# Expert 0's weights in two column halves, moved steps around the attention, and query forms made from the split query

## The chip, the cores and the metric

The program runs on the 8 NeuronCores of one Trainium2 chip. Each core computes one sequence of the batch by itself (512 tokens of 128 values); nothing is exchanged. The metric is the device time of the slowest core, in microseconds (us).

## What is computed

A block of three residual steps: half a mixture of experts, a linear attention with second-order features, half a mixture again, with the same weights in both mixtures.

```python
x = x + 0.5 * ffn(layernorm(x))
x = x + attn(layernorm(x))
x = x + 0.5 * ffn(layernorm(x))

def attn(x, gamma, w_q, w_kv, w_out):        # 8 heads of 16
    n = rms_norm(x, gamma)
    q, (k, v) = heads(n @ w_q) * 16 ** -0.5, heads(n @ w_kv)
    q, k = taylor(q), taylor(k)              # [1, x, x_i x_j / sqrt(2)]
    kv_state = einsum('bhnd,bhne->bhde', k, v)
    den = einsum('bhnd,bhd->bhn', q, sum of k over n)
    out = einsum('bhnd,bhde->bhne', q, kv_state) / max(den, 1e-5)
    return out @ w_out

def ffn(x, gate_w, gate_b, w1, b1, w2, b2):  # 8 experts, top 2
    probs = softmax(x @ gate_w.T + gate_b)
    gate = probs where in the top 2, else 0
    y_e = relu(x @ w1[e] + b1[e]) @ w2[e] + b2[e]
    return sum over e of gate[:, e] * y_e
```

x is (8, 512, 128), w1 (8, 128, 512), w2 (8, 512, 128), w_q (128, 128), w_kv (128, 256), all float32.

## The kernel before

The program is written engine by engine, each with a list of instructions of its own that runs in order; semaphores join the lists.

**Products.** TensorE (PE) multiplies in a rounded 32-bit form (fp32r). To keep float32's precision each operand is split into a high part (rounded by ScalarE, ACT) and a low part (the rest, subtracted by VectorE, DVE, or by GpSimd, POOL), and a product becomes three: high x high, high x low, low x high (`three`, L774).

**The mixture** (`ffn`; FFN1 and FFN2) computes all 8 experts for all tokens, in 32 units. `mm1` (L779) makes 128 hidden columns for 512 tokens, or two times 128 for 256 tokens, in a bank of `z`; ACT rounds them with the ReLU (`round_h`), DVE subtracts (`split_h`); `mm2` (L804), three units later (LAG), multiplies with w2 into `y`. DVE multiplies each finished block by its gate (`gate_y`), POOL adds it up. The banks of z are used again after two or three units (`z_bank`). `misc` (L1056) on PE and `before_split`, `after_split` on DVE put the other steps at given units.

**Weights.** Parts 2e and 2e + 1 are w1 and w2 of expert e. Part 0 is loaded by ACT's queue, the others by SP's. PE multiplies w1 with `less_last` (`project_weights`, L899; plain float32, which runs as two passes per matmul), for experts 0 and 1 with the bias b1 added by products with `b1_col`; ACT and DVE split the result. Expert e's projection stands at unit PROJECT_UNIT[e] of FFN1, expert 2's behind unit 2's mm1. For experts 2 to 7, b1 is transposed by PE (`transpose_bias`) and split by ACT (`round_bias`, L596) and DVE (L1459), and two small DMAs of SP (`place_bias`, L413) write its parts into row 127 of w1h and w1l. SP's list is, in short:

```python
load_part(2); load_part(1); load_part(3)
place_bias(0)          # waits for b1_hi
place_bias(1)          # waits for b1_lo
for e in (2, 3, 4):
    load_part(2 * e); load_part(2 * e + 1)
```

`keep_busy(n)` (L1098) is n filler products on PE.

**The attention.** Tokens come in two halves (g = 0, 1) of two chunks of 128. `keys_values(g)` (L949) makes keys and values, ACT copies them (`copy_kv`, `place_kv`), DVE and POOL make the key features (`key_features` L1315, `key_pairs` L547, both into `phk`, a part of `stage`), `sum_keys` (L983) sums them over tokens; `transpose_kv` (L996), `place_kvA` (ACT) and `place_kvB` (DVE) lay the state out. The features of the queries are squares of linear forms: 10 groups of 128 forms for each half, made from the normalized tokens with the widened weights `wu_h`, `wu_l`, three products each (`query_forms(g, p)` makes two groups, L967), and squared by ACT (`square`, L690). `heads_den` and `heads_out` (L1024, L1034) multiply features and state, DVE inverts and divides, `project(g)` (L1039) multiplies with w_out, DVE adds that to x (`add_attention`); statistics, POOL's power (`inverse_deviation`, L468) and the normalization lead to FFN2, whose first 8 units are of half 0. Half 1's attention, from heads_den(1) on, runs within FFN2's first units; its normalized tokens are transposed at unit 7.

## Time and profile before

| | |
|---|---|
| median of 3 runs | 146.63 us (146.49 to 146.76) |
| the profiled execution | 146.29 us; span of its slowest core 144.2 us |
| spans of the 8 cores | 143.4 to 144.2 us |
| granted TensorE clock | 1.00 on every core |
| busy: PE, DVE, ACT, POOL | 95%, 70%, 49%, 33% of the span |

The profile is of one execution, on its slowest core, core 0. L12 is line 12 of the kernel. In a timeline each line has start and duration in us, engine and line, the operation, output<-input with shapes, and how many such instructions follow each other; a bracket at the end has the engine's idle time before it and what ended that. PE's products are pipelined: a duration includes the way through the array, and what a product costs is the distance from its start to the next one's. SPq and ACTq are the DMA queues of those engines.

### The profile page before, as it was taken

To read this page: it belongs to the slowest core of one execution; us is meant where nothing else is said; L and a number is where in the kernel's file an instruction comes from. 1 tells how busy PE (TensorE), PEld (TensorE's weight loads), DVE (VectorE), ACT (ScalarE), POOL (GpSimd) and SP (SyncE) were. 2 spreads that over 40 slices of the span, in tenths; PEclk is the share of its full clock that TensorE was granted. 3 is DMA by queue.
4 is the path that set the end of the run, shared out by engine and by line. 5 is a ranking of instruction groups with operands and counts; after the bars stand their busy time and mean duration, and the time that the engine had idled before them with its cause. 6 is when DMAs were issued, how large, how long until landed. Compare 5 with 4: busy or idle time off the path is not lost.

```text
span 144.2 us, 2865 instructions; the slowest of 8 cores (143.4 to 144.2 us)
## 1 busy us (share of the span) xinstructions
PE 137.7 (95%) x1038; PEld 117.5 (81%) x1038; DVE 100.6 (70%) x256; ACT 69.9 (49%) x141; POOL 47.8 (33%) x73
## 2 busy tenths in 40 slices
PE   6999999999999999998899999999799999999992
PEld 6687977777789999987778678689799998788991
DVE  2649996575876866976794655997599747557482
ACT  3146648776764654353665164163434544343410
POOL 7507223346296394349340010001222014032130
DMA  3569897282010251230000000005000056300102
GB/s 110 108 180 232 211 293 198 29 170 60 0 41 9 36 62 41 41 36 0 0 5 0 0 5 2 5 2 57 16 5 0 5 88 106 102 15 22 36 0 73
DMA packets 10119, 8.65 MB, mean 60 GB/s; under 512 B 1458, under 2 KB 8306, under 8 KB 10106
## 3 DMA queue, kind: packets, MB, share of 16 engines
q1 hardware_dynamic: 9962, 8.22, 25.9%
q10 hardware_dynamic: 144, 0.26, 0.5%
q8 instruction: 8, 0.13, 0.4%
q14 instruction: 5, 0.04, 0.1%
HBM read 8.16 MB, written 0.29 MB: 59 GB/s over the span
## 4 chain that ended last, share of the span: by engine, by line
PE 72%; issue 16%; DVE 5%; POOL 4%; ACT 1%; POOLq 0%; DVEq 0%
PE z L796 6%; PE y L776 5%; PE y L777 5%; PE y L775 5%; PE z L801 5%; PE z L797 5%; PE N L775 3%; PE Q L914 3%; PE N L776 3%; PE N L777 3%; PE y L1101 3%; PE DEN L801 2%; PE DEN L796 2%; PE DEN L797 2%; PE N L991 2%
## 5 line engine op out<-in xcount | busy, mean ns | idle before, releaser
L594 ACT ACTIVATE hh<-z 128x512 fp32r<-128x512 f32 x46 | 27.6, 599 | 34.3 <-PE z L801 34.0
L1152 DVE SCALAR_TENSOR_TENSOR hl<-z,hh 128x512 fp32r<-128x512 f32 x46 | 31.5, 687 | 16.9 <-ACT hh L594 16.3
L524 POOL TENSOR_TENSOR acc<-acc,gy 128x256 f32<-128x256 f32 (+1 forms) x18 | 16.6, 924 | 40.0 <-DVE gy L1176 40.0
L775 PE MATMUL y<-hh,w2h 128*128 128x256 f32 (+1 forms) x72 | 24.2, 336 | 0.0
L796 PE MATMUL z<-xTh,w1h 128*128 128x256 f32 (+1 forms) x76 | 22.4, 313 | 0.3 <-DVE w1l L1299 0.3
L776 PE MATMUL y<-hl,w2h 128*128 128x256 f32 (+1 forms) x72 | 21.9, 304 | 0.0
L777 PE MATMUL y<-hh,w2l 128*128 128x256 f32 (+1 forms) x72 | 21.9, 304 | 0.0
L797 PE MATMUL z<-xTh,w1l 128*128 128x256 f32 (+1 forms) x76 | 21.6, 303 | 0.0
L801 PE MATMUL z<-xTl,w1h 128*128 128x256 f32 (+1 forms) x76 | 18.1, 303 | 0.0
L1152 DVE SCALAR_TENSOR_TENSOR hl<-DEN,hh 128x512 fp32r<-128x512 f32 x18 | 12.4, 690 | 7.8 <-ACT hh L594 7.6
L594 ACT ACTIVATE hh<-DEN 128x512 fp32r<-128x512 f32 x18 | 10.8, 600 | 11.0 <-PE DEN L801 10.8
L516 POOL TENSOR_TENSOR w2l<-stage,w2h 128x512 fp32r<-128x512 f32 x8 | 10.3, 1295 | 16.7 <-ACT w2h L646 16.7
L796 PEld LDWEIGHTS z<-xTh,w1h 128*128 128x128 f32 x76 | 14.3, 188 | 1.9 <-issue 0.6
L470 POOL TENSOR_TENSOR rstd<-var,mhalf 128x2 f32<-128x2 f32 x6 | 4.2, 700 | 33.1 <-DVE var L1206 27.1
L775 PEld LDWEIGHTS y<-hh,w2h 128*128 128x128 f32 x72 | 13.5, 188 | 1.9 <-issue 0.7
L776 PEld LDWEIGHTS y<-hl,w2h 128*128 128x128 f32 x72 | 13.6, 189 | 1.7 <-issue 1.2
L797 PEld LDWEIGHTS z<-xTh,w1l 128*128 128x128 f32 x76 | 14.3, 188 | 0.7
L777 PEld LDWEIGHTS y<-hh,w2l 128*128 128x128 f32 x72 | 13.6, 188 | 0.7
L801 PEld LDWEIGHTS z<-xTl,w1h 128*128 128x128 f32 x76 | 12.1, 188 | 0.7
L775 PE MATMUL N<-hh,w2h 128*128 128x256 f32 (+1 forms) x32 | 10.8, 339 | 0.0
L776 PE MATMUL N<-hl,w2h 128*128 128x256 f32 (+1 forms) x32 | 9.8, 308 | 0.0
L777 PE MATMUL N<-hh,w2l 128*128 128x256 f32 (+1 forms) x32 | 9.8, 307 | 0.0
(233 smaller groups left out, 283.2 us busy)
## 6 DMA issues: line engine op xcount, KB each, us to landing
stage<-in_w SPq DMA_DIRECT2D x15, 256.0 KB, 6.7
gate<-gates_dr SPq DMA_DIRECT2D x14, 128.0 KB, 4.5
gate<-gates_dr SPq DMA_DIRECT2D x6, 256.0 KB, 5.5
stage<-in_w ACTq DMA_DIRECT2D x1, 256.0 KB, 3.4
x<-in_x SPq DMA_DIRECT2D x2, 128.0 KB, 3.0
out<-x SPq DMA_DIRECT2D x2, 128.0 KB, 1.7
phq<-in_wkv SPq DMA_DIRECT2D x1, 128.0 KB, 6.6
phq<-in_wq SPq DMA_DIRECT2D x1, 64.0 KB, 6.1
```

The lines of the kernel that those rows point to most:

```text
L516: pool.tensor_tensor(part_lo[n][rows], stage[rows, n, :], part_hi[n][rows].bitcast(F32), ALU.subtract).then_inc(w_lo[n], 1)
L524: pool.tensor_tensor(acc[:, tokens(q)], acc[:, tokens(q)], gy[:, q % 2, 0:width(q)], ALU.add).then_inc(acc_done, 1)
L594: act.activation(hh[:, v % RING, :], z_of(v), ACT.Relu).then_inc(h_hi, 1)
L775: pe.matmul(out, a_hi, b_hi, start=start, stop=False)
L776: pe.matmul(out, a_hi, b_lo, start=False, stop=False)
L777: return pe.matmul(out, a_lo, b_hi, start=False, stop=stop)
L796: pe.matmul(out[:, cc * w:(cc + 1) * w], w1h[:, e, col], x_hi, start=(cc == 0), stop=False)
L797: pe.matmul(out[:, cc * w:(cc + 1) * w], w1l[:, e, col], x_hi, start=False, stop=False)
L801: mm = pe.matmul(out[:, cc * w:(cc + 1) * w], w1h[:, e, col], x_lo, start=False, stop=(cc == len(cols) - 1))
L914: mm = pe.matmul(projected(e), less_last[:, :], stage[:, 2 * e, :], start=True, stop=(e >= COLUMN_EXPERTS))
L1101: pe.matmul(y[:, 0, 0:P], filler[:, :], filler[:, :], start=True, stop=True)
L1152: dve.scalar_tensor_tensor(hl[:, v % RING, :], z_of(v), 0.0, hh[:, v % RING, :].bitcast(F32), ALU.max, ALU.subtract).then_inc(h_lo, 1)
```

## The change

1. Expert 0's w1 is projected, rounded and subtracted in two halves of its columns (`project_first`, `round_first`, `split_first`). Unit 0 waits for the first half, unit 1 for both.
2. On PE the bias transpose moves behind the second half, and two fillers go; on ACT `round_bias` moves behind both halves; on DVE the subtraction of b1's low part moves behind the first `split_h`. Unit 2 waits for it. SP's list is unchanged.
3. Transpose, rounding and subtraction of the second half of tokens move from unit 0 to unit 1.
4. The query is made first (`queries`, three products of 256 columns for each half), split by ACT and DVE (`round_query`, `split_query`), and each group of forms is two products of a 0/1 matrix `forms_of` with its parts. The matrix is built from `ident` by the steps that widened w_q; one scaling (w_q itself) and one rounding are added, one subtraction goes.
5. `key_features(0, 0)` moves on DVE behind the split of the raw tokens; ACT squares the last forms of half 0 before `place_kvA`; PE makes one pair of forms, not two, between the state and the output product of half 0.
6. In FFN2 the output product of half 1 moves ahead of unit 5's products, its addition and statistics from unit 5 to 4, POOL's power from 6 to 5, the normalization from 6 to 5.

```diff
-SCALE_UNITS, JOIN_UNITS, ROUND_UNITS, LO_UNITS = (8, 9, 10, 11, 12, 14, 15), (18, 20, 21), (20, 22, 23), (24, 25)
+SCALE_UNITS, JOIN_UNITS, ROUND_UNITS, LO_UNITS = (8, 9, 10, 11, 12, 14, 15, 16), (18, 20, 21), (20, 22, 23, 24), (25,)
 PROJECT_UNIT = {1: 1, 2: 2, 3: 5, 4: 9, 5: 11, 6: 13, 7: 15}
...
-wu_h, wu_l = sb("wu_h", [P, QCH, P], F32R), sb("wu_l", [P, QCH, P], F32R)
+forms_of = sb("forms_of", [P, QCH, P], F32R)
+wq_h, wq_l = sb("wq_h", [P, P], F32R), sb("wq_l", [P, P], F32R)
+qh, ql = sb("qh", [P, T], F32R), sb("ql", [P, T], F32R)
...
 wq_w = place("phq", HEADS, KW).rearrange("p (h i) -> p h i", h=HEADS)
+wq_s = place("phq", D)
...
+query_full, query_hi, query_lo = sem("query_full"), sem("query_hi"), sem("query_lo")
...
-w_projected = [sem(f"w_projected{e}") for e in range(E)]
+w_projected = sem("w_projected")
...
+def query_bank(g):
+    return (DEN[:, 0:TH], y[:, 1, 0:TH])[g]
+
 def half(g):
...
     return Q_tok if i == 2 * NH - 1 else M_tok
+
+def first_columns(a):
+    return slice(a * CU * P, (a + 1) * CU * P)
+
+def first_bank(a):
+    return (Q_bank, y[:, 1, :])[a][:, 0:CU * P]
...
-    def attention_lo(step):
-        part = slice(step * QCH // 2, (step + 1) * QCH // 2)
-        pool.wait_ge(attn_rounded, step + 2)
-        pool.tensor_tensor(wu_l[:, part, :], wu[:, part, :], wu_h[:, part, :].bitcast(F32),
-                           ALU.subtract).then_inc(wu_ready, 1)
+    def attention_lo():
+        pool.wait_ge(attn_rounded, 4)
+        pool.tensor_tensor(wq_l[:, :], wq_s, wq_h[:, :].bitcast(F32), ALU.subtract).then_inc(wq_ready, 1)
...
                 if u in LO_UNITS:
-                    attention_lo(LO_UNITS.index(u))
+                    attention_lo()
                 if u == 29:
                     inverse_deviation(LN_ATTN)
-            elif u == 6:
+            elif u == 5:
                 inverse_deviation(LN2 + 1)
...
                 for n in range(PARTS):
-                    pool.wait_ge(w_lo[n], 1)
+                    pool.wait_ge(w_lo[n], 2 if n == 0 else 1)
                 pool.memset(phk[:, :, :, FA + FB_ONE + 1:FF], 0.0).then_inc(attn_cst, 1)
...
         if parts[n][0] == 1:
-            act.wait_ge(w_projected[parts[n][1]], 1)
+            act.wait_ge(w_projected, parts[n][1] + 2)
         else:
...
         act.activation(part_hi[n][rows], source_of(n)[rows, :], ACT.Copy).then_inc(w_hi[n], 1)
+
+    def round_first(a):
+        act.wait_ge(w_projected, a + 1)
+        act.activation(w1h[:, 0, first_columns(a)], first_bank(a), ACT.Copy).then_inc(w_hi[0], 1)
...
             act.wait_ge(wu_zeroed, 1)
+        one = ident[:, :].rearrange("p (h i) -> p h i", h=HEADS)
         out, src, by = (
-            (k_out[:, :, 0:DH], k_in, gam), (k_out[:, :, DH:KW], k_in[:, :, 0:ND], gam),
-            (wkv_f[:, C_V:KVW], wkv[:, D:2 * D], gam),
-            (wq_w[:, :, 0:DH], wq, gam_q), (wq_w[:, :, DH:KW], wq[:, :, 0:ND], gam_q),
-            (wuA[:, :, 0, :], wq, gam_q), (wuB[:, :, FB_LIN:FB_ONE], wq, gam_q))[step]
-        act.activation(out, src, ACT.Copy, scale=by[:, 0:1]).then_inc(attn_scaled, 1)
+            (k_out[:, :, 0:DH], k_in, gam[:, 0:1]), (k_out[:, :, DH:KW], k_in[:, :, 0:ND], gam[:, 0:1]),
+            (wkv_f[:, C_V:KVW], wkv[:, D:2 * D], gam[:, 0:1]),
+            (wq_w[:, :, 0:DH], one, 1.0), (wq_w[:, :, DH:KW], one[:, :, 0:ND], 1.0),
+            (wuA[:, :, 0, :], one, 1.0), (wuB[:, :, FB_LIN:FB_ONE], one, 1.0),
+            (wq_s, wq.rearrange("p h i -> p (h i)"), gam_q[:, 0:1]))[step]
+        act.activation(out, src, ACT.Copy, scale=by).then_inc(attn_scaled, 1)
...
             act.activation(wkv_h[:, :], M[:, 0:KVW], ACT.Copy).then_inc(attn_rounded, 1)
-        else:
+        elif step < 3:
             part = slice((step - 1) * QCH // 2, step * QCH // 2)
             act.wait_ge(wu_joined, len(JOIN_UNITS))
-            act.activation(wu_h[:, part, :], wu[:, part, :], ACT.Copy).then_inc(attn_rounded, 1)
+            act.activation(forms_of[:, part, :], wu[:, part, :], ACT.Copy).then_inc(attn_rounded, 1)
+        else:
+            act.wait_ge(attn_scaled, len(SCALE_UNITS))
+            act.activation(wq_h[:, :], wq_s, ACT.Copy).then_inc(attn_rounded, 1)
...
         act.activation(phk[:, t, :, FA + FB_ONE], ksum[:, t, :], ACT.Copy, scale=-1.0, bias=2.0).then_inc(v_copied, 1)
+
+    def round_query(g):
+        act.wait_ge(query_full, g + 1)
+        act.activation(qh[:, half(g)], query_bank(g), ACT.Copy).then_inc(query_hi, 1)
...
             if f == FFN1:
-                if u == 0:
+                if u == 1:
                     round_xT(LN1 + 1)
...
     first_bias()
+    round_first(0)
+    round_xT(LN1)
+    round_first(1)
     round_bias()
-    round_part(0)
-    round_xT(LN1)
     ffn(FFN1)
+    round_query(0)
     square(0, 0)
...
     round_xT(LN_ATTN + 1)
+    square(0, 4)
     place_kvA()
-    square(0, 4)
+    round_query(1)
     for p in range(QCH // 2 - 1):
...
                 pe.wait_ge(b1_placed, 32)
+        if v == 2:
+            pe.wait_ge(b1_lo, 1)
         need(pe, h_lo, last_in(Z_BANK, v) + 1)
         opens = q in OPENING and k == 0
+        if v == 1:
+            pe.wait_ge(w_lo[0], 2)
         if opens:
...
+    def project_first(a):
+
+        if a == 0:
+            pe.wait_ge(less_last_ready, 1)
+            pe.wait_ge(w_loaded[0], 16)
+            pe.wait_ge(b1_col_ready, 1)
+        pe.matmul(first_bank(a), less_last[:, :], stage[:, 0, first_columns(a)], start=True, stop=False)
+        for k in range(CU):
+            mm = pe.matmul(first_bank(a)[:, k * P:(k + 1) * P], b1_col[:, 0, a * CU + k, :], ident[:, :],
+                           start=False, stop=(k == CU - 1))
+        mm.then_inc(w_projected, 1)
+
     def project_weights(e):
...
-        if e == 0:
-            pe.wait_ge(less_last_ready, 1)
+        if e == 1:
+            pe.wait_ge(w_lo[0], 2)
         elif e == 2:
...
         mm = pe.matmul(projected(e), less_last[:, :], stage[:, 2 * e, :], start=True, stop=(e >= COLUMN_EXPERTS))
-        if e == 0:
-            transpose_bias()
-            pe.wait_ge(b1_col_ready, 1)
         if e < COLUMN_EXPERTS:
...
                                start=False, stop=(k == KC - 1))
-        mm.then_inc(w_projected[e], 1)
+        mm.then_inc(w_projected, 1)
...
+    def queries(g):
+
+        xT_ready(LN_ATTN + g)
+        if g == 0:
+            pe.wait_ge(h_lo, UNITS)
+            pe.wait_ge(wq_ready, 1)
+        else:
+            pe.wait_ge(gy_done, FIRST_OF[FFN2])
+        three(query_bank(g), wq_h[:, :], wq_l[:, :], nTh[:, half(g)], nTl[:, half(g)], True, True).then_inc(query_full, 1)
+
     def query_forms(g, p):
...
         if p == 0:
-            xT_ready(LN_ATTN + g)
+            pe.wait_ge(query_hi, g + 1)
+            pe.wait_ge(query_lo, g + 1)
         if n < 2:
             pe.wait_ge(h_lo, UNITS)
-            pe.wait_ge(wu_ready, 2)
         else:
...
             j = 2 * p + a
-            mm = three(z[:, n % 2, a, :], wu_h[:, j, :], wu_l[:, j, :], nTh[:, half(g)], nTl[:, half(g)],
-                       True, True)
+            pe.matmul(z[:, n % 2, a, :], forms_of[:, j, :], qh[:, half(g)], start=True, stop=False)
+            mm = pe.matmul(z[:, n % 2, a, :], forms_of[:, j, :], ql[:, half(g)], start=False, stop=True)
         mm.then_inc(q_full, 1)
...
                 pe.wait_ge(q_squared, QCH)
+            if f == FFN2 and u == 5:
+                pe.wait_ge(gT_plain, 2)
+                project(1)
             if u < UNITS:
...
         if f == FFN1:
-            if u == 0:
+            if u == 1:
                 transpose_xn(LN1 + 1)
...
                 transpose_gates(1)
-            if u == 5:
-                pe.wait_ge(gT_plain, 2)
-                project(1)
             if u == 7:
...
     pe.wait_ge(ident_ready, 1)
-    project_weights(0)
+    project_first(0)
     keep_busy(1)
     transpose_xn(LN1)
-    keep_busy(3)
+    project_first(1)
+    transpose_bias()
+    keep_busy(1)
     ffn(FFN1)
+    queries(0)
     transpose_acc(1)
...
     transpose_kv()
-    query_forms(1, 0)
+    queries(1)
     heads_den(0)
     heads_out(0)
-    query_forms(1, 1)
+    query_forms(1, 0)
     pe.wait_ge(wo_loaded, 16)
     project(0)
-    for p in range(2, QCH // 2):
+    for p in range(1, QCH // 2):
         query_forms(1, p)
...
+    def split_first(a):
+        dve.wait_ge(w_hi[0], a + 1)
+        dve.tensor_tensor(w1l[:, 0, first_columns(a)], first_bank(a), w1h[:, 0, first_columns(a)].bitcast(F32),
+                          ALU.subtract).then_inc(w_lo[0], 1)
+
     def add_ffn(r, g):
...
                               ALU.mult).then_inc(kvB_ready, 1)
+
+    def split_query(g):
+        dve.wait_ge(query_hi, g + 1)
+        dve.tensor_tensor(ql[:, half(g)], query_bank(g), qh[:, half(g)].bitcast(F32), ALU.subtract).then_inc(query_lo, 1)
...
             if u == 0:
+                dve.wait_ge(b1_hi, 1)
+                dve.tensor_tensor(b1r[:, 1, :], DEN[0:E * KC, 0:P], b1r[:, 0, :].bitcast(F32),
+                                  ALU.subtract).then_inc(b1_lo, 1)
+            if u == 1:
                 split_xT(LN1 + 1)
...
                 normed(LN_ATTN)
-            if u == 35:
-                key_features(0, 0)
         else:
...
                 invert_den(HC + u - 1)
-            if u == 5:
+            if u == 4:
                 add_attention(1)
                 statistics(LN2 + 1)
-            if u == 6:
+            if u == 5:
                 normed(LN2 + 1)
...
     normed(LN1)
-    dve.wait_ge(b1_hi, 1)
-    dve.tensor_tensor(b1r[:, 1, :], DEN[0:E * KC, 0:P], b1r[:, 0, :].bitcast(F32), ALU.subtract).then_inc(b1_lo, 1)
-    split_part(0)
+    split_first(0)
     split_xT(LN1)
     normed(LN1 + 1)
+    split_first(1)
     ffn(FFN1)
+    split_query(0)
     add_ffn(RES1 + 1, 1)
...
     dve.tensor_tensor(xTl[:, half(1)], M[:, 0:TH], xTh[:, half(1)].bitcast(F32), ALU.subtract).then_inc(raw_lo, 1)
+    key_features(0, 0)
     key_features(0, 1)
...
     place_kvB()
+    split_query(1)
     invert_den(0)
```

## Rows read from the trace of the kernel before

**Rows 1.** The page: busy us of each engine, share of span, instructions.
```profile
PE 137.7 (95%) x1038; PEld 117.5 (81%) x1038; DVE 100.6 (70%) x256; ACT 69.9 (49%) x141; POOL 47.8 (33%) x73
```

**Rows 2.** PE's waits: who for whom, us in total, times, longest.
```profile
PE M L864 <- DVE xn L1215: 0.9, 1, 0.9
PE M L871 <- DVE x L1304: 0.9, 1, 0.9
...
PE z L796 <- DVE w1l L1299: 0.3, 1, 0.3
```

**Rows 3.** PE in time, 4 to 14 us: start, duration, line, shapes, count.
```profile
4.70 1.92 PE L914 MATMUL Q<-stage,less_last 128*128 128x512 f32 x2
...
9.23 0.39 PE L796 MATMUL z<-xTh,w1h 128*128 128x256 f32 x1 [0.30 <-DVE w1l L1299]
...
13.50 1.02 PE L914 MATMUL N<-stage,less_last 128*128 128x512 f32 x2
```

**Rows 4.** The chain of waits, 1 to 12 us: start, us, line, count.
```profile
1.12 3.79 PE y L1101 x16
...
4.91 1.71 PE Q L914 x2
...
11.21 0.86 PE y L914 x2
```

**Rows 5.** Core 6: the first product of the mixture in time.
```profile
8.24 0.39 PE L796 MATMUL z<-xTh,w1h 128*128 128x256 f32 x1 [0.30 <-DVE w1l L1299]
```

**Rows 6.** DVE and ACT in time, 7 to 11 us.
```profile
7.16 0.28 DVE L1459 TENSOR_TENSOR b1r<-DEN,b1r 32x128 fp32r<-32x128 f32 x1 [0.77 <-ACT b1r L599]
...
8.35 0.38 ACT L612 ACTIVATE xTh<-M 128x256 fp32r<-128x256 f32 x1
...
10.23 0.60 ACT L594 ACTIVATE hh<-z 128x512 fp32r<-128x512 f32 x1 [1.50 <-PE z L801]
...
10.87 0.69 DVE L1152 SCALAR_TENSOR_TENSOR hl<-z,hh 128x512 fp32r<-128x512 f32 x1 [0.85 <-ACT hh L594]
```

**Rows 7.** SP's queue in time, 8 to 9 us.
```profile
8.04 0.74 SPq L416 DMA_DIRECT2D w1l<-b1r  x1
8.82 0.51 SPq L408 DMA_DIRECT2D stage<-in_w  x1
```

**Rows 8.** DMA issues, that at 8.82: count, KB, us to landing.
```profile
stage<-in_w SPq DMA_DIRECT2D x1, 256.0 KB, 3.8
```

**Rows 9.** DMA issues of the page: the first weight load.
```profile
stage<-in_w ACTq DMA_DIRECT2D x1, 256.0 KB, 3.4
```

**Rows 10.** POOL and DVE in time, 64 to 69 us.
```profile
64.71 3.66 POOL L552 TENSOR_TENSOR stage<-kv 128x896 f32<-128x896 f32 x2
...
68.43 0.41 DVE L1304 SCALAR_TENSOR_TENSOR x<-M,x 128x256 f32<-128x256 f32 x1
```

**Rows 11.** Line L1323: ns shortest/median/longest, first and last start.
```profile
L1323 DVE SCALAR_TENSOR_TENSOR stage<-kv x4: 279/594/1905, 66.6 to 74.5; 128x128 f32<-128x128 f32 x4
```

**Rows 12.** PE in time, 66 to 83 us.
```profile
66.61 0.71 PE L846 MATMUL M<-ident,gy 128*128 128x128 f32 x4
...
77.99 0.64 PE L1014 MATMUL DEN<-phq,stage 128*32 128x128 f32 x16
...
82.15 0.28 PE L777 MATMUL z<-nTh,wu_l 128*128 128x256 f32 x1
82.27 0.60 PE L1042 MATMUL M<-wo,stage 128*128 128x128 f32 x4
```

**Rows 13.** ACT in time, 77 us.
```profile
77.02 0.45 ACT L703 ACTIVATE stage<-DEN 128x128 f32<-128x128 f32 x2 [0.60 <-PE DEN L999]
```

**Rows 14.** DVE and PE in time, 98 to 104 us.
```profile
98.95 0.41 DVE L1311 TENSOR_TENSOR x<-M,x 128x256 f32<-128x256 f32 x1
...
102.73 0.42 DVE L1235 TENSOR_TENSOR xTl<-M,xTh 128x256 fp32r<-128x256 f32 x1
...
103.39 0.40 PE L801 MATMUL z<-xTl,w1h 128*128 128x256 f32 x2
```

More of the change, by code:

```diff
@@ L302, in macaron @@
             [sem(f"w_hi{n}") for n in range(PARTS)], [sem(f"w_lo{n}") for n in range(PARTS)], sem("gw_split"))
-        gam_ready, attn_scaled, wu_zeroed, wu_joined, wk_step, attn_rounded, wkv_ready, wu_ready = (
+        gam_ready, attn_scaled, wu_zeroed, wu_joined, wk_step, attn_rounded, wkv_ready, wq_ready = (
             sem(n) for n in
-            ("gam_ready", "attn_scaled", "wu_zeroed", "wu_joined", "wk_step", "attn_rounded", "wkv_ready", "wu_ready"))
+            ("gam_ready", "attn_scaled", "wu_zeroed", "wu_joined", "wk_step", "attn_rounded", "wkv_ready", "wq_ready"))
+        query_full, query_hi, query_lo = sem("query_full"), sem("query_hi"), sem("query_lo")
         z_done, h_hi, h_lo = sem("z_done"), sem("h_hi"), sem("h_lo")
         less_last_ready, b1_col_zeroed, b1_col_ready = sem("less_last_ready"), sem("b1_col_zeroed"), sem("b1_col_ready")
-        w_projected = [sem(f"w_projected{e}") for e in range(E)]
+        w_projected = sem("w_projected")
         gwb_loaded, gb_loaded = sem("gwb_loaded"), sem("gb_loaded")
```

## The prediction, made before the changed kernel was run

> **What bounds the kernel now.** I read the busy shares first, then PE's waits, then the timelines of PE's neighbours at the three places that the change touches. The page gives PE 95% of the span [rows 1], and PE's list of waits has a few places with 0.3 to 0.9 us each behind its start [rows 2]. In between, PE's products follow each other without a hole: one of 256 columns takes 0.12 us to the start of the next (82.15 to 82.27, [rows 12]), and that pace holds from the mixture's first product to the end. A microsecond taken from PE's own work or from one of its waits is therefore one of the span, as long as no other wait opens. The other thing to see is the SP queue: two small bias DMAs that wait for ACT and DVE, and behind them all weights from part 4 on [rows 7]. PE uses part 4 (w1 of expert 2) in its projection at 13.50 [rows 3].
>
> The sum is made against the profiled execution: 144.2 us from first to last instruction on the slowest core, 146.29 in all, 0.34 under the median of 146.63. I carry differences over to the median.
>
> **Part 1, the start.** Before: PE projects all of expert 0 from 4.70, two passes of 512 columns for which the chain of waits has 1.71, while the same pair later has 0.86 [rows 3, 4]. The granted clock stands at 1.00 in the profile all through, so its level is read from these rows: the pace of 1.2 GHz, then that of 2.4. On core 6 the pace changes earlier and the first product of the mixture starts at 8.24, against 9.23 on core 0 [rows 3, 5]. The kernel's time is the slowest core's, so I take core 0.
> After, PE does half of the columns first: 0.86 at the slow pace, then four bias products at 0.21, together until 6.4; a filler (0.4); the transposes (0.3); the second half at the full pace, 0.43 + 4 x 0.11 = 0.87; the bias transpose and one filler, 0.4. That ends at about 8.4. ACT rounds a half in 0.38 and DVE subtracts it in about the same, beside PE, so PE's wait of 0.3 for w1l goes [rows 2, 6]. First product of the mixture: 8.4 instead of 9.23. The moved transpose of the second token half gives this back: it now stands right before the product that needs it, and with two units (0.8 each), the projection of expert 1 (1.7), the transposes and ACT's rounding (0.38 and two handovers) in line, that product starts at about 12.6 and the projection behind it could start at 13.4, against 13.50. At best the start gives 0.1.
> But of a moved step every wait counts. The high part of b1 is now rounded behind both halves on ACT, and its low part is subtracted on DVE behind the first split of h. That split needs ACT's first hh, which began 1.00 behind the first product (9.23 to 10.23); the split came 0.64 behind that (10.87) and takes 0.69 [rows 3, 6]. From 8.4: hh at 9.4, split from 10.05, the subtraction (0.28) done at 10.95, against 7.16 + 0.28 = 7.44 before [rows 6]. On SP the second bias DMA waits for it and holds the queue for 0.78 (8.04 to 8.82), so part 4 is issued at 11.75 instead of 8.82, 2.9 later; it took 3.8 to land [rows 7, 8]: 15.55 instead of 12.6. Before, that was 0.9 ahead of its use; now PE stands at its projection from about 13.4 until 15.6, and the projection moves from 13.50 to 15.6: **+2.1 us**. Bounds: a landing of 3.4 (the first weight DMA, [rows 9]) to 4.2 (as much above 3.8 as that is below), and a first product between 8.1 and 8.7: +1.4 to +2.8. The weights behind part 4 come late by the same 2.9 at most and their users by 2.1, and their slack is larger than part 4's by the order of the code (expert 3 is projected three units later, the others every second unit), so this is paid once. The further scaling and rounding on ACT and the subtraction fewer on POOL lie beside a PE that does not wait there: nothing; without that cover they would cost about 1 us.
>
> **Part 2, the attention.** The 20 forms lose one product each and 6 products are added for the queries: 60 - 40 - 6 = 14 fewer, at 0.12 us 1.6 us of PE's work. PE is not alone on the path here:
> a) POOL multiplied key pairs from 64.71 on for 3.66. DVE's scalar_tensor_tensor of key_features(0, 0), started at 66.6, took 1.905, until POOL was done; the same form takes 0.279 at its shortest in this trace, which I use for the moved one [rows 10, 11]. The residual addition had its data at 66.61 + 0.71 = 67.32, but stood behind it until 68.43, and PE waited 0.9 for x [rows 2, 10, 12]. After, the key features follow the raw split (about 69.4, POOL done), and the addition starts at 67.45, as the query products push its data by 0.1. So x of the second half comes 0.95 earlier, and so do its keys, their features and their sum. The new round trip (three products from 65.9, ACT 0.38, DVE about 0.4) ends at 67.3, beside the transposes of the sums; PE's forms start at 67.3, which costs 0.1 to 0.2, not on this path.
> b) Behind the key sums PE did six products ahead of the transposes of the state; with four it is 0.25 earlier again (75.3). ACT now squares the last forms (0.7) ahead of place_kvA (0.45), so the denominators wait for ACT: squares until 76.2, place_kvA until 76.55, denominators at 76.6 instead of 77.99 [rows 12, 13]: 1.4 earlier. DVE's split of the second query ends at 77.4, ahead of the first denominator's arrival.
> c) The output product stood behind six products of forms until 82.27, 0.2 longer than its data; with four it starts with its data, 1.6 earlier [rows 12]. From there a chain of addition, statistics, POOL's power and normalization leads to the second pass; four pairs of forms, 4 x 0.47 = 1.9, lie inside it. Their squares on ACT (0.6 each) come just in line with the scaling of the second chunk: 0.05 late. Second pass: **-1.55 us**. Bounds: -1.0 (DVE's statistics now fall beside the end of POOL's key pairs; no row shows these two together) and -1.8 (no loss at ACT).
> The rule behind a): the Trainium skill ("GPSIMD Engine Reference", Specifications) has POOL's SBUF interfaces in contention with DVE instructions that have two SBUF inputs or run in a two-port mode. The trace agrees for two inputs; by that rule the addition and the query split, which read one operand from PSUM, are not held.
>
> **Part 3, the second pass.** PE waited 0.9 for the second half's normalization (xn L1215, [rows 2]). The output product of that half moves ahead of unit 5's products (0.7 on PE), its addition ahead of DVE's split of unit 5: from 98.95 to 97.5 [rows 14]. DVE then does the split of unit 5 until 100.0 and the normalization until 100.5, and PE reaches the transposes, 1 us earlier than before, without a wait. What is late next: DVE splits unit 7 and then xT, which was ready at 102.73 + 0.42 = 103.15, now at about 102.65; the third product of unit 8, at 103.39 before, has to wait for it [rows 14]. So **-0.75** remains of about 1. Bounds: 0 (the split of unit 5 is so late that unit 7 waits for its bank; its margin is 0.05) and -1.05.
>
> **Sum.** +2.1 - 1.55 - 0.75 = -0.2 us: 146.1 for the profiled execution, **146.4 us** for the median. What the change gains in two places is nearly paid back by the SP queue at the start.
>
> **The rivals.**
> - Rival A, the weights do not hold PE: part 4 lands by 13.4. Against it: issued at 11.75 it would have to land in 1.7, and the quickest weight shown took 3.4 [rows 9]. For it: the issue time is worked out through six steps, and if DVE's subtraction came 2 us earlier, it would be so. Then the start gives 0.1: 146.63 - 0.1 - 1.55 - 0.75 = 144.2.
> - Rival B, slower: the clock falls in the new gap. PE stands for some 2.1 us, twice its longest wait so far. If its clock fell to the lower level, its products would start 0.23 apart until it rises, and at the start of the kernel it worked from 1.12 until 6.62 at that pace, to the end of the slow pair [rows 4]; half of 5.5 us is 2.7 lost: 149.1. It decides from the point where a gap brings the level down; the gaps of 0.9 did not. The Trainium skill ("TensorE: Matmul & The Clock Gate", What's actually happening) says that an idle PE goes back to the half rate; no row here shows a gap of this size.
> - Rival C, a smaller loss: ACT is late before the denominators. With squares, place_kvA and rounding of the query in one line there, the attention gives only the 0.6 of the wait for x and what is left of it: 146.63 + 2.1 - 0.6 - 0.75 = 147.4. For it: ACT becomes the last there, as worked out; against it: ACT's 0.6 of idle time before place_kvA [rows 13].
>
> **How the numbers follow.** Forecast 0.68, A 0.10, B 0.10, C 0.12. A measurement of this kernel can tell about 0.2%, 0.3 us, from no change: faster is under 146.34, slower over 146.92. The forecast's own spread is 145.4 to 147.3, as its bounds do not all fall together; of its 0.68, 0.32 lie below 146.34, 0.24 within, 0.12 above. A adds 0.10 to faster; B and most of C (0.09) go to slower, the rest of C to no change. Faster 0.42, same 0.27, slower 0.31. The range leaves out most of A and B: 145.1 to 147.9.
>
> **What would show it.** On SP, part 4 issued near 11.7 and landing past 15; in PE's waits a new one of about 2 us for the DMA at the third projection (right), or none (A). Products behind it 0.12 apart (right) or 0.23 (B). The wait for x at L871 under 0.2, PE's first product of the second pass 0.5 later than before (2.1 - 1.55), and the 0.9 wait for xn L1215 down to 0.3 or less, in one place or split over two. The prediction fails if the bias subtraction gets onto DVE before its first split, or if units 5 and 7 collide in their bank.

## The result, and the profile after

The changed kernel takes 149.65 us (149.34 to 151.22, 4 runs) where the kernel before takes 146.56 (146.32 to 146.76) beside it: a ratio of 1.0233, interval 1.0160 to 1.0306. It is slower by 3.1 us. The forecast was 146.4 with a range of 145.1 to 147.9, so the time lies outside it, 0.55 above the price of Rival B. (The ratios of this document leave out executions over 1.5% above the fastest of their kernel, or with one die over 1% longer at a lower clock; the medians hold all.)

The page of the changed kernel, its profiled execution of 149.61 us on its slowest core, core 5 (the busy line, then TensorE's granted clock in 40 slices of 3.7 us, in tenths):

```profile
span 147.6 us, 2845 instructions; the slowest of 8 cores (143.3 to 147.6 us)
...
PE 138.8 (94%) x1022; PEld 118.2 (80%) x1022; DVE 99.6 (67%) x259; ACT 70.3 (48%) x146; POOL 45.1 (31%) x72
...
PEclk9999559999999999999999999999999999999999
```

PE has 16 instructions fewer than before (14 products less in the attention, two fillers less at two instructions each, one more product of two passes in the halved projection), and was busy for longer. Two slices have a clock of about a half where the kernel before had none. The view of all cores tells more:

```profile
core 0: 144.0 us, clock 0.999
core 1: 147.0 us, clock 0.977
core 2: 145.3 us, clock 0.988
core 3: 145.6 us, clock 0.988
core 4: 143.7 us, clock 1.000
core 5: 147.6 us, clock 0.977
core 6: 143.3 us, clock 0.998
core 7: 145.0 us, clock 0.988
```

Three cores kept their clock and need 143.3 to 144.0 us, as all cores did before (143.4 to 144.2) and as the forecast has it (144.2 - 0.2 = 144.0). On the other five a mean clock of 0.988 or 0.977 means that 1.2% or 2.3% of the span's clock pulses were missing: 1.7 us on cores 2, 3 and 7, 3.4 us on cores 1 and 5. The metric is the slowest core's time, so it has the 3.4. In the other three executions five or six cores fell as well (0.966 to 0.988), not always the same ones, and on both dies.

Where that begins: PE's waits on core 5 (waited for, total, times, longest), which answer to [rows 2].

```profile
PE N L957 <- DMA stage<-in_w: 1.9, 1, 1.9
...
PE DEN L827 <- ACT xTh L623: 0.6, 1, 0.6
PE M L895 <- DVE xn L1268: 0.5, 1, 0.5
```

The first is new: the third projection waits for part 4. The waits for w1l and for x (L1362 here) are gone. So is the 0.9 for the second half's normalization in the second pass: between 90 and 110 us PE waits for nothing on this core. The 0.5 for xn is another one, of the first half at the start:

```profile
7.11 0.44 PE L895 MATMUL M<-ident,xn 128*128 128x128 f32 x2 [0.46 <-DVE xn L1268]
```

A new one of 0.6 stands before the products of the second token half.

How it comes about is in the timelines of core 5, by the steps of the forecast. DVE:

```profile
10.12 0.69 DVE L1205 SCALAR_TENSOR_TENSOR hl<-z,hh 128x512 fp32r<-128x512 f32 x1 [0.81 <-ACT hh L605]
10.73 0.27 DVE L1468 TENSOR_TENSOR b1r<-DEN,b1r 32x128 fp32r<-32x128 f32 x1
```

SP, which holds part 4 (L421, the last line) behind the second bias DMA:

```profile
9.02 0.83 SPq L429 DMA_DIRECT2D w1h<-b1r  x1
11.03 0.74 SPq L429 DMA_DIRECT2D w1l<-b1r  x1
11.81 0.55 SPq L421 DMA_DIRECT2D stage<-in_w  x1
```

And PE, the products of the second token half, with the wait ahead of it, and the projection behind it:

```profile
12.85 0.36 PE L827 MATMUL DEN<-xTh,w1h 128*128 128x256 f32 x1 [0.56 <-ACT xTh L623]
...
15.63 1.19 PE L957 MATMUL N<-stage,less_last 128*128 128x512 f32 x1 [1.86 <-DMA stage<-in_w]
```

Part 4 is issued at 11.81, and the projection starts 3.8 later, at 15.63. The forecast's 11.75 and 15.6 were worked out for core 0, whose first product came late before. There the same instructions read:

```profile
11.67 0.51 SPq L421 DMA_DIRECT2D stage<-in_w  x1
14.98 1.10 PE L957 MATMUL N<-stage,less_last 128*128 128x512 f32 x2 [1.35 <-DMA stage<-in_w]
```

So on core 0 the projection moves by 1.5 (13.50 to 14.98), on core 5 by 2.95 (12.68 to 15.63). What follows is seen in stretches of the same core (length, PE busy and its instructions, granted clock, DMA share, GB/s), then in the same stretches of core 4, which waited for 0.8 only:

```profile
15.00:16.00 1.00, 0.37 (x1) 0.53 1.24 247
17.00:18.00 1.00, 1.00 (x5) 0.50 1.09 189
21.00:22.00 1.00, 1.00 (x6) 0.55 1.02 291
22.00:24.00 2.00, 2.00 (x13) 1.00 0.96 237
```

```profile
17.00:18.00 1.00, 1.00 (x11) 1.00 0.87 205
22.00:24.00 2.00, 2.00 (x16) 1.00 0.99 312
```

A clock of 0.50 is 1.2 GHz. The same two products with w2, first on core 5, then on core 4, show the pace:

```profile
20.47 0.41 PE L802 MATMUL y<-hh,w2h 128*128 128x256 f32 x1
20.68 0.41 PE L803 MATMUL y<-hl,w2h 128*128 128x256 f32 x1
```

```profile
17.20 0.28 PE L802 MATMUL y<-hh,w2h 128*128 128x256 f32 x1
17.32 0.28 PE L803 MATMUL y<-hl,w2h 128*128 128x256 f32 x1
```

They start 0.21 apart on core 5 and 0.12 apart on core 4, and PE is busy all the time on both. By the shares of 0.53 and 0.55 in the first and last stretch, core 5 was at the lower level for some 6.8 us, the first 0.6 of them still in the wait. All eight cores in this execution, by the same views: PE's wait at the third projection, and the granted clock from 17 to 24 us:

| core | 0 | 1 | 2 | 3 | 4 | 5 | 6 | 7 |
|---|---|---|---|---|---|---|---|---|
| wait, us | 1.3 | 1.4 | 1.3 | 1.5 | 0.8 | 1.9 | 0.9 | 1.2 |
| clock | 1.00 | 0.67 | 0.77 | 0.77 | 1.00 | 0.65 | 1.00 | 0.81 |

The cores with a wait under 1 us kept the level; of the six with more, five lost it. The fall need not come in the wait. On core 2 the projection started at 14.83, and PE was busy from there on:

```profile
15.00:16.00 1.00, 1.00 (x5) 1.00 0.74 260
16.00:17.00 1.00, 1.00 (x10) 0.88 1.23 170
17.00:18.00 1.00, 1.00 (x6) 0.50 0.58 144
```

Its clock fell almost 2 us behind the wait and was back at 1.00 after 3.4 us. Cores 3 and 7 fell in the same way, cores 1 and 5 in the wait. The wait of 0.6 for xTh ends about 1 us ahead of the long one on every core, so the idle time in this stretch is that much more than the table has.

### The profile page after: what moved, and what is told of

It is laid out like the page before. It is cut to its first block, busy times and chain, and to the rows that moved or that the text cites. A ratio compares the mean times of both kernels' runs of the same rounds, so it can differ in the third digit from the quotient of the medians.

```text
span 147.6 us, 2845 instructions; the slowest of 8 cores (143.3 to 147.6 us)
## 1 busy us (share of the span) xinstructions
PE 138.8 (94%) x1022; PEld 118.2 (80%) x1022; DVE 99.6 (67%) x259; ACT 70.3 (48%) x146; POOL 45.1 (31%) x72
## 4 chain that ended last, share of the span: by engine, by line
PE 75%; issue 6%; DVE 6%; DMA 5%; POOL 3%; ACT 2%; SPq 1%; POOLq 0%; DVEq 0%
PE z L827 7%; PE z L832 6%; PE y L802 6%; PE z L828 6%; PE y L803 6%; PE y L804 6%; PE N L802 3%; PE N L803 3%; PE N L804 3%; DMA x<-in_x 3%; DMA stage<-in_w 2%; PE DEN L832 2%; PE DEN L827 2%; PE DEN L828 2%; PE Q L957 2%
## 5 line engine op out<-in xcount | busy, mean ns | idle before, releaser
L827 PE MATMUL z<-xTh,w1h 128*128 128x256 f32 (+1 forms) x76 | 22.9, 319 | 0.1
L605 ACT ACTIVATE hh<-DEN 128x512 fp32r<-128x512 f32 x18 | 10.8, 598 | 11.3 <-PE DEN L832 11.2
L832 PEld LDWEIGHTS z<-xTl,w1h 128*128 128x128 f32 x76 | 12.3, 192 | 0.9 <-DVE xTl L1288 0.2
```

The costliest lines, as they stand in the source:

```text
L605: act.activation(hh[:, v % RING, :], z_of(v), ACT.Relu).then_inc(h_hi, 1)
L827: pe.matmul(out[:, cc * w:(cc + 1) * w], w1h[:, e, col], x_hi, start=(cc == 0), stop=False)
L832: mm = pe.matmul(out[:, cc * w:(cc + 1) * w], w1h[:, e, col], x_lo, start=False, stop=(cc == len(cols) - 1))
```

## The experiments

The theory: the steps of the forecast are there, and the wait at the third projection brings the clock down on most cores. Rivals: the new attention is worth less than thought and the clock has another cause; or DMA traffic, which is high there, slows PE.

### The late subtraction alone

```diff
 # the kernel before, DVE; PE's third unit waits for b1_lo
-            dve.wait_ge(b1_hi, 1)
-            dve.tensor_tensor(b1r[:, 1, :], DEN[0:E * KC, 0:P], b1r[:, 0, :].bitcast(F32), ALU.subtract).then_inc(b1_lo, 1)
...
                     if u == 0:
+                        dve.wait_ge(b1_hi, 1)
+                        dve.tensor_tensor(b1r[:, 1, :], DEN[0:E * KC, 0:P], b1r[:, 0, :].bitcast(F32),
+                                          ALU.subtract).then_inc(b1_lo, 1)
                         split_xT(LN1 + 1)
```

> The kernel before with one step moved: DVE subtracts b1's low part behind its first split of h instead of ahead of expert 0's split (and PE's third unit waits for it). Theory (the moved subtraction holds the SP queue, part 4 comes late, PE stands in front of its third projection, and on some cores the clock then falls to its lower level): the subtraction ends at about 11.8 instead of 7.4, part 4 is issued near 12.6 and lands near 16.4, PE's third projection starts near 16.4 instead of 13.5; the wait is 2.9 us, longer than in the changed kernel, so at least as many cores lose their clock (mean 0.977 on them), each by about 3 us more: 149.5 to 152.5. Rival (the loss of the changed kernel comes from its attention or its column halves): 146.5, no core under 0.99.

Measured: 152.41 us (151.36 to 154.93), ratio 1.0345 (1.0232 to 1.0458). This one moved instruction costs 5 to 6 us (5.1 by the ratio, 6.0 by the medians). SP on its slowest core, core 5:

```profile
11.55 0.74 SPq L416 DMA_DIRECT2D w1l<-b1r  x1
12.34 0.55 SPq L408 DMA_DIRECT2D stage<-in_w  x1
```

Part 4 is issued at 12.34 where the same core had 8.10 before, on the others 2.8 to 4.6 later than before. PE waits for it between 1.9 and 2.3 us by core, and seven of eight cores fall in the profiled execution: clocks 0.976 to 0.988, spans 148.1 to 149.3. Core 6 waited for 2.1 us as well, kept 1.00 and took 146.2. In the other three executions six, eight and five cores fell. So a late part 4 is enough for both losses, the lateness and the clock, with nothing of the new attention in the kernel; and the length of the wait alone does not say which core falls.

### Parts 4 and 5 ahead of the bias DMAs

```diff
 # the changed kernel, SP
             load_part(3)
+            load_part(4)
+            load_part(5)
             place_bias(0)
             place_bias(1)
-            for e in (2, 3, 4):
+            for e in (3, 4):
```

> The changed kernel with the loads of parts 4 and 5 ahead of the two bias DMAs in SP's list, nothing else. Theory: part 4 is issued before 6 us and lands ahead of its use, PE's wait of up to 1.9 us before the third projection is gone, the clock stays at 1.00 on all cores, and the kernel shows what the rest gains: 143.5 to 144.8 (rival A of the prediction, 144.2, less what the attention gave too little). Rival (the clock falls for another reason, the fewer fillers or the 0.6 us wait for the moved transpose): cores at 0.977 stay and the time is 146 to 148.

Measured: 144.60 us (144.45 to 146.55), ratio 0.9881 (0.9790 to 0.9971); clocks 0.998 and 1.00 on all cores.

```profile
5.52 0.50 SPq L421 DMA_DIRECT2D stage<-in_w  x1
...
9.04 0.83 SPq L429 DMA_DIRECT2D w1h<-b1r  x1
```

Part 4 leaves at 5.52, the wait for it is gone, and with it 5.0 us of the changed kernel's time. The bias is as late as in the changed kernel and PE does not wait for it. The order of one queue turns a loss of 3.1 into a gain of 1.8. The wait of 0.6 for xTh remains, and the fillers are as few as in the changed kernel, so neither brings the clock down by itself.

### Fillers in the gap

Both runs keep the late part 4 and give PE filler products ahead of the third projection, six or two (each filler shows as two instructions in the trace).

```diff
 # the changed kernel, PE
                             if PROJECT_UNIT[e] == u:
+                                if e == 2:
+                                    keep_busy(6)        # 2 in the second run
                                 project_weights(e)
```

> The changed kernel with six more filler products on PE (1.3 us) ahead of the third projection, where it waits for part 4. SP's list as in the changed kernel, so the projection starts as late as there (about 15 to 15.6). This parts the wait itself from the fall of the clock. Theory: with PE at work in the gap the clock stays at 1.00 on all or nearly all cores, spans 143.5 to 144.5, time 146.0 to 146.8, the forecast of the prediction. Rival (fillers do not matter, the lateness alone costs): 149 to 150 as the changed kernel, cores at 0.977.

> The changed kernel with two filler products, not six, ahead of the third projection. They start when PE has nothing else and shorten the idle stretch by about 0.5 us, so that 0.3 to 1.5 us of it are left, by core. Theory (the length of the idle stretch decides, and it was 0.8 to 1.9 by core in the changed kernel): fewer cores fall to the lower level, but some still do: 147 to 149, with the median's interval wide. Rival (any product in the stretch keeps the level): 146.8 as with six fillers and 1.00 on all cores. Second rival (the fillers' place does nothing, only a full stretch does): 149.6.

Measured with six: 146.85 us (146.17 to 149.19, 10 runs), ratio 1.0012 (0.9973 to 1.0051), clocks 0.998 to 1.00, spans 143.1 to 144.4. With two: 147.87 (147.48 to 148.20), ratio 1.0099 (1.0079 to 1.0119). With six, on the slowest core:

```profile
13.40 1.50 PE L1153 MATMUL y<-filler 128*128 128x128 f32 x12
15.43 1.10 PE L957 MATMUL N<-stage,less_last 128*128 128x512 f32 x2 [0.53 <-DMA stage<-in_w]
```

The projection is nearly as late as without fillers (15.43), and the clock stays: no core is under 0.997 in any of the ten executions, where each of the four without fillers has five or six under 0.99. So the lateness alone gives the forecast's time, and the rest, 149.65 - 146.85 = 2.8 us of the medians, is the clock. DMA is as busy in both (share of 0.94 from 17 to 24 us on this core, 0.96 on core 5 without fillers), so it is not the cause. The longest of the ten, 149.19, had one core at 147.2 with a clock of 1.00; the kernel before has such executions too (148.45, a core at 146.4 with 1.00), and what they are no trace shows. With two fillers one or two cores of eight fell in each of the four executions. In the profiled one it was that with the longest rest of the wait:

```profile
13.39 0.61 PE L1153 MATMUL y<-filler 128*128 128x128 f32 x4
15.11 1.10 PE L957 MATMUL N<-stage,less_last 128*128 128x512 f32 x2 [1.11 <-DMA stage<-in_w]
```

Its clock was 0.60 from 17 to 18 us, 2 us behind the wait, and 0.67 from 18 to 22, its span 145.6; the other seven waited for 0.47 to 0.99, kept the level and took 143.0 to 144.1. A shorter gap makes fewer cores fall, and one is enough for the metric.

### The new attention with the old start, with and without the second pass

The first run has the changed kernel's attention and second pass, and the start of the kernel before (whole projection of expert 0, b1's low part ahead of the mixture, second token half in unit 0). The second also puts the steps of the second pass back.

```diff
 # the changed kernel, PE; ACT, DVE and POOL in the same way
-            project_first(0)
+            project_weights(0)
             keep_busy(1)
             transpose_xn(LN1)
-            project_first(1)
-            transpose_bias()
-            keep_busy(1)
+            keep_busy(3)
```

```diff
 # second run only
-                    if f == FFN2 and u == 5:
-                        pe.wait_ge(gT_plain, 2)
-                        project(1)               # ahead of unit 5's products
...
+                    if u == 5:
+                        pe.wait_ge(gT_plain, 2)
+                        project(1)               # behind them
```

> The changed kernel with the start of the one before (expert 0 projected as a whole, b1's low part first, the second token half transposed in unit 0, the old fillers): only the attention and the second pass are changed. Theory: all clocks 1.00, third projection at 13.5 as before, and the gains of the attention (1.2 by the undisturbed cores of the changed kernel, 1.55 as predicted) and of the second pass (0.5, 0.75 as predicted) remain: 144.3 to 144.9. Rival (the attention loses time by itself): 146.5 or more.

> The kernel before with the change's attention alone (query made first, forms from the 0/1 matrix, key_features(0, 0) moved, squares before place_kvA); start and second pass as before. It measures part 2 by itself. The run with the old start (144.46, so 1.9 gained) has the output addition 1.33 earlier and the second pass's first products 1.24 earlier than the kernel before; so 145.1 to 145.3 here, 1.2 gained. As predicted (1.55) it would be 144.9. Rival (the attention gains nothing by itself): 146.4. PE's wait of 0.9 for xn L1215 must be back.

Measured: 144.46 us (144.11 to 144.55), ratio 0.9843 (0.9765 to 0.9920), and without the second pass 144.88 (144.46 to 144.94), ratio 0.9887 (0.9872 to 0.9902). In the medians the attention is worth 1.6 us and the second pass 0.4 more. In the traces the attention is worth less: from the mixture's first product to the second pass's first it takes 76.16 where the kernel before took 77.33, 1.2 less. The median of 144.88 lies under the 145.1 to 145.3 expected from the trace with the second pass. The second pass is worth 0.7 from its first product to the third product of unit 8 (16.13 for 16.83), and 0.6 by the first product of unit 9. Around the first of the attention's steps, on DVE of the slowest core (the split of the query, then the residual addition):

```profile
66.79 0.43 DVE L1391 TENSOR_TENSOR ql<-DEN,qh 128x256 fp32r<-128x256 f32 x1 [0.27 <-ACT qh L712]
67.33 0.42 DVE L1358 SCALAR_TENSOR_TENSOR x<-M,x 128x256 f32<-128x256 f32 x1
```

The addition starts at 67.33 where it started at 68.43 [rows 10], and no 1.9 us instruction stands ahead of it.

### One half of the attention's change at a time

The first run takes the kernel before and moves key_features(0, 0) on DVE, nothing else. The second has all of the new attention but this move.

```diff
 # the kernel before, DVE
-                    if u == 35:
-                        key_features(0, 0)
...
+            key_features(0, 0)
             key_features(0, 1)
```

> The kernel before with one step moved: key_features(0, 0) on DVE behind the split of the raw tokens. Forms, query and everything else as before. If DVE's standing beside POOL (1.905 us for a step of 0.28) is what held the path, x of the second half comes 1.1 earlier and the second pass 0.9 to 1.0: 145.4 to 145.6. If PE's own work was the bound there, it gains only PE's wait partly: 146.0 to 146.3.

> The attention of the change with key_features(0, 0) where it was: new query and forms alone, 14 products fewer. DVE then does the key features before it splits the query, so the first forms wait for POOL's pair multiplication too. Theory (path, not PE's work, is what counts): the forms by themselves give 0.1 to 0.4, 146.0 to 146.4. Rival (work taken from PE counts in full): 1.6 less, 144.8.

Measured: the move alone 145.29 us (145.22 to 145.51), ratio 0.9927 (0.9914 to 0.9941). All but the move 146.72 (146.47 to 147.35, 11 runs), ratio 1.0015 (0.9989 to 1.0042). The move alone takes 1.2 us off (1.0 from first product to first product), with the same addition at 67.30:

```profile
67.30 0.42 DVE L1304 SCALAR_TENSOR_TENSOR x<-M,x 128x256 f32<-128x256 f32 x1 [0.80 <-PE M L846]
```

The 14 products fewer by themselves take nothing off, against 0.1 to 0.4 expected, and the timeline of DVE without the move shows why:

```profile
65.97 1.90 DVE L1377 SCALAR_TENSOR_TENSOR stage<-kv 128x128 f32<-128x128 f32 x1
67.79 0.41 DVE L1391 TENSOR_TENSOR ql<-DEN,qh 128x256 fp32r<-128x256 f32 x1
```

The key features take their 1.90 again beside POOL's pairs, and now two things stand behind them, the addition and the split of the query, for which PE waits. Its list of waits, and its stretches on the same core (columns as above):

```profile
PE z L1027 <- issue: 1.6, 1, 1.6
```

```profile
66.00:68.00 2.00, 0.69 (x6) 1.00 0.00 0
68.00:70.00 2.00, 1.40 (x10) 1.00 0.00 0
70.00:72.00 2.00, 1.93 (x5) 0.50 0.00 0
72.00:74.00 2.00, 2.00 (x22) 0.65 0.00 0
```

("issue" stands where the profile shows no event that ended the wait; the product needs ql, which DVE finished at 68.20.) Here the level falls again, on four of eight cores (0.988, spans 144.7 to 145.0), at another place and with no DMA traffic on this core. The four that kept it took 144.4 to 144.7, so even they have no gain: from first product to first product they need 77.75, where the kernel before has 77.4 on most cores, and the four that fell need 78.7.

All eight cores had this wait at the same length. Core 2 (first line) kept the level, core 7 lost it:

```profile
68.86 0.35 PE L1027 MATMUL z<-qh,forms_of 128*128 128x256 f32 x1 [1.61 <-issue]
68.31 0.36 PE L1027 MATMUL z<-qh,forms_of 128*128 128x256 f32 x1 [1.61 <-issue]
```

The wait ended between 67.94 and 68.31 on the four that fell, and between 68.81 and 69.02 on the four that did not. So with one and the same wait, what parts the cores in this execution is its moment in time, which follows from how early a core's mixture began (8.3 to 8.6, or 9.1 to 9.3). That the moment is the cause is not shown by it.

### A version that beats both

The weights first, and the transposes, rounding and split of the second token half back in unit 0; the halves of expert 0 stay. Beside it a version with the weights first, the old start and no halves, to see what the halves are worth.

```diff
 # the changed kernel with the weights first; PE, and ACT and DVE in the same way
-                    if u == 1:
+                    if u == 0:
                         transpose_xn(LN1 + 1)
```

> The run with the weights ahead of the bias DMAs, and the second token half transposed, rounded and subtracted in unit 0 again. The wait of 0.6 for xTh before the third unit goes, and the first product starts near 8.5. Theory (column halves gain about 0.6 to 0.8 once nothing behind them takes it back): 143.7 to 144.1, against 144.6 with the transpose in unit 1. Rival (the start is then held by the landing of part 2 or 4, or by the second half's columns): 144.4 to 144.7.

> The start of the kernel before with the new attention and second pass, and parts 4 and 5 loaded ahead of the two bias DMAs. It shows what the halves of expert 0 are worth by themselves, beside the same kernel with halves and the second token half in unit 0 (143.65). Theory (in the old start part 4 landed 0.9 us ahead of its use, so an earlier load gives nothing, and the halves give 0.8 us): 144.5, like 144.46 with the old order of SP, and 0.8 above the version with halves. Rival (the gain of 0.8 comes from the order of the DMAs): 143.7.

Measured: 143.65 us (143.46 to 143.70), ratio 0.9807 (0.9794 to 0.9821), with the halves; 144.41 (144.34 to 146.05), ratio 0.9888 (0.9854 to 0.9923), without. All clocks are 0.997 or more in both. With halves, slowest core:

```profile
PE 135.5 (96%) x1022; PEld 116.0 (82%) x1022; DVE 99.9 (71%) x259; ACT 70.5 (50%) x146; POOL 45.1 (32%) x72
```

```profile
12.73 1.02 PE L959 MATMUL N<-stage,less_last 128*128 128x512 f32 x2
```

The third projection starts at 12.73 and waits for nothing; in the kernel before it stood at 13.50 [rows 3]. So the halves are worth 0.8 us as soon as the second token half does not move with them. The order of the DMAs without them is worth nothing (144.41 beside 144.46), as part 4 was early enough in the old start. The version with both halves and moved transposes (144.60) has lost the 0.8 to the transposes and the wait of 0.6 for xTh, both in PE's line there. With the same number of products, PE is busy for 3.3 us less than in the changed kernel on its slowest core: that is the clock, in another column.

## Why the prediction was wrong

**Which step failed.** Rival B, in its sentence on the point from which it decides: "the gaps of 0.9 did not". That gaps of 0.9 us leave the level alone is all that the rows could say. The sum put the cost of the clock behind a gap of about 2 us at nothing, and the chances gave it 0.10. The runs show waits of 1.2 to 1.9 us that brought the clock to 1.2 GHz on five of eight cores, 1.9 to 2.3 us on seven of eight in the kernel with the late subtraction alone, and 1.11 us on one of eight with two fillers. With a metric that is the slowest of eight cores, the question was not whether a core falls but whether any does, and I did not ask it that way. Nor is length all: with the same 1.61 us four cores fell and four did not. The Trainium skill ("TensorE: Matmul & The Clock Gate", What's actually happening) has an idle PE at 1.2 GHz and a busy one at 2.4. The stretches agree on the two levels, with 0.50 within the fall and 1.00 on both sides of it; but in that execution three of the five cores fell while PE was busy behind the wait.

**The price of Rival B** was 2.7 us, half of 5.5. Measured is half of some 6.8, or 3.4 us by the mean clock of core 5, and 2.8 by the medians with and without fillers. With the sum's 146.4 it makes 149.8, and the median is 149.65.

**The start, +2.1.** The steps held; the size on the core that they were worked out for did not. Core 0 had its first product at 8.36 (forecast 8.4), the subtraction on DVE from 10.59 until 10.86 (10.95) and part 4 issued at 11.67 (11.75), but part 4 landed in 3.2 us, not 3.8, and the projection came at 14.98, not 15.6: +1.5, at the lower end of +1.4 to +2.8. That core 5 shows 15.63 is luck, as it began its mixture at 8.41 in the kernel before and gained nothing there: its projection is 2.95 later. Core 4, which kept its clock in both profiles, has it 1.98 later (12.68 to 14.66). For the slowest core's time the loss without the clock is the difference between six fillers and the old start: 146.85 - 144.46 = 2.4. Rival A, that the weights would not hold PE, is out. The wait of 0.6 for xTh was not listed, though the time of that product was right (12.6; measured 12.3 to 12.9 by core): ACT's rounding was counted into the line, but not as idle time of PE, and it stands just ahead of the long wait.

**The attention, -1.55.** The medians have -1.6, the traces less. From the mixture's first product, the denominators come 1.2 earlier in the run with the attention alone (1.4 written down), the output product 1.3 (1.6) and the second pass 1.2 (1.55); where the medians' other 0.4 comes from no row shows. The first step, that the addition stands behind key features which POOL slows, is 1.2 of the medians and 1.0 of the traces by itself, where 0.95 was written down. The other steps give 0.4 in the medians with the move and nothing without it. Rival C, ACT too late before the denominators, is out: ACT's squares and place_kvA were done near 76.6, as worked out, and the denominators started at 76.70 (forecast 76.6) in the run with the old start.

**The second pass, -0.75.** 0.7 in the trace at the point that the forecast names, 0.4 in the medians (ranges 144.11 to 144.55 and 144.46 to 144.94), inside the bounds of 0 and -1.05. A first 0.1 is lost by unit 9; where the rest stays is not shown.

**What would show it.** Of the signs named ahead, the issue of part 4 (11.3 to 11.9 by core) and the wait for x at L871 (gone) came out right, and so did the wait for xn L1215, forecast at 0.3 or less: in the second pass no core has one. A landing past 15 and a wait of about 2 us show on core 5 only; the other waits are 0.8 to 1.5. Products behind the wait were at the pace of B on core 5 (0.21 apart, for 0.23) and at the forecast's on cores 0, 4 and 6. The first product of the second pass came 0.88 later on core 4, not 0.5: 1.98 later at the projection, and 1.10 of it won back behind it.

**What stays open.** Why a wait of 1.3 us left core 0 at its level and one of 1.2 did not leave core 7 there, and why core 6 kept it through 2.1 in the kernel with the late subtraction. The run without the move points at the moment of the wait as well as its length, but no run shifts a wait in time with all else the same.

## What to carry to other kernels

When an instruction moves behind another, follow what its result releases on the queues, down to the issue of large loads: here a subtraction of 0.27 us held 256 KB of weights for 3 us. A new stall of PE has two prices, its length and the chance of a stretch at half clock, here about 3 us; take that chance for the slowest of all cores, and where the trace shows only shorter gaps, don't read it as small. Products saved on PE are no gain while PE waits for another engine's work there: move that work first, and measure the parts of a change alone.

## What was not expected of the hardware

- PE fell to 1.2 GHz in, or up to 2 us behind, waits of 1.1 to 2.3 us, and stayed there for 3.4 or 6.8 us in the changed kernel, almost all of it fully busy. It happened behind a DMA (L957) and behind DVE (L1027) alike. With waits of the same length, 1.61 us, four cores fell and four did not.
- A DVE instruction of 128x128 with two SBUF operands took 1.90 us beside POOL's key pairs in the kernel before and in the run without the move, and 0.28 behind them (L1323 at 69.39 in the run with the move alone). The Trainium skill ("GPSIMD Engine Reference", Specifications) names two SBUF inputs of a DVE instruction as a case of contention with POOL; the trace agrees: in the kernel before it ended at 68.5, and POOL's second multiplication at 68.4. The residual addition, which has one operand in PSUM, took 0.42 beside POOL's multiplication in the run with the move alone.
